# A prefetch hint for TensorE's jump out of a finished expert, and the pair counter placed ahead of the even experts' code

## The chip, the core and the metric

The kernel runs on one core of one Trainium2 chip. The metric is the device time of one execution in microseconds, from runs without a profile; the median of three is compared. Durations inside the kernel come from one further execution, the profiled one.

## What is computed

The reference is a gated cross-attention followed by a gated mixture of experts, over 4096 tokens of width 512:

```python
x = x + tanh(g_xattn) * attention(layernorm(x), ctx)          # 77 context rows per batch
x = x + tanh(g_ffn) * moe(layernorm(x))
# moe: 8 experts, top 2 of them for each token, at most 1280 tokens an expert
h  = silu(einsum('ech,ehi->eci', xe, gate_w)) * einsum('ech,ehi->eci', xe, up_w)
ye = einsum('eci,eih->ech', h, down_w) * top_g[..., None]      # inner width 2048
out = zeros_like(x).at[tok_idx].add(ye)
```

How many tokens an expert gets is known only when the kernel runs. The change touches only the expert part, and in it only TensorE's instruction stream.

## The kernel before, in words

The attention and the routing come first. Then the eight experts run one after the other. An expert's inner width of 2048 is cut into eight chunks of 256; a loop over four turns (`PAIRS`) does two chunks in each turn. Every float32 product is made of three matmuls (`three_passes`, L1286 to L1288) on operands that are split into a head and a rest. ScalarE and VectorE split the weights, form silu(gate) times up and add the down products into `y`; SyncE loads the weights; GpSimd gathers the next expert's rows and, after an expert, adds its output rows into DRAM with indirect DMAs.

TensorE's code is specialised by how many token slots an expert fills: 25 widths from 896 to 1280 in steps of 16 (`choices`), each for even and for odd experts (two buffers for the rows alternate), so 50 bodies. A body is `name` (one turn without its first blocks), `name_goes_on` (back to the next turn, L1446) and `name_ends` (the last turn is over, L1448 to L1452). All of it is code of TensorE alone (`only_pe`), laid out in memory in the order in which the `with only_pe(...)` blocks are written.

A register `pair` counts pairs of experts, a register `turn` the turns. The control flow at the border between two experts is this:

- `name` ends with the compare on `turn` (L1441) and goes to `name_ends`.
- `name_ends` waits for the next expert's rows, issues the 24 matmuls of that expert's first block (`first_block`), and jumps (L1452). An even expert jumps to `odd_expert`. An odd expert jumps to `next_pair`, which adds 1 to `pair` (L1427) and compares (L1428): on to `even_expert`, or to `last_pair` and out.
- `even_expert` and `odd_expert` (`begin`) read the next expert's count and walk a tree of compares (`by_width`, L1374). Its leaf carries a prefetch hint (L1401), which names the body that will be entered, and jumps (L1402) to `even_announced` or `odd_announced`. That issues the next 24 matmuls, walks a second tree of compares and enters the body (L1406). So the jump L1406 has a hint some 5 us ahead of it; the jump L1452 has none.

In the program text `even_expert` comes first, then `odd_expert`, then `next_pair`, `last_pair` and the 50 bodies.

Of the kernel before, what the change touches and what calls it, by code (L numbers as in the profile page):

```python
# [34 lines left out]
E = 8  # L35
# [25 lines left out]
def flamingo_layer(nc, x, ctx_in, g_xattn, g_ffn, Wq, bq, Wk, bk, Wv, bv, router, gate_w, up_w, down_w, out):  # L61
# [9 lines left out]
    with whole:  # L71
# [931 lines left out]
        with ExitStack() as ctx:  # L1003
# [272 lines left out]
            def _(pe):  # L1276
# [47 lines left out]
                def first_block(q, par, e, k, w):  # L1324

                    m = e * PAIRS + k
                    u0 = m * (2 * UNITS) + w * UNITS
                    if q == 0:
                        pe.wait_ge(w_split, m * 6 + (3 * w + 3))
                    gate_and_up(q, w, par, u0, *BLOCKS[0], UNIT[q][2], gate_done, up_done)  # L1330
                    next_rows(q, m, w)
                    if w == 1 and q == 0:
                        tally_piece(table_bank, k, e * NP + (k + NP), hot, facts)

                def rest_of_chunk(slots, par, e, k, w):

                    m = e * PAIRS + k
                    u0 = m * (2 * UNITS) + w * UNITS
                    y0 = m * (2 * ST) + w * ST
                    start = BLOCKS[1][0]  # L1340
                    third = slots - 2 * P if slots > TAIL else slots
                    for q in range(NI, NM):
                        gate_and_up(q, w, par, u0, start, third - start, UNIT[q][2], gate_done, up_done)
                        next_rows(q, m, w)
                    if slots > TAIL:
                        for q in range(NM, UNITS):
                            gate_and_up(q, w, par, u0, third, 2 * P, UNIT[q][2], tail_gate_done, tail_up_done)
                    else:
                        pe.sem_inc(tail_gate_done, NTL)
                        pe.sem_inc(tail_up_done, NTL)  # L1350
                    for t in range(MT):
                        for n, (c0, _) in enumerate(BLOCKS):
                            if c0 == t * P:
                                pe.wait_ge(h_split, u0 + (n + 1) * NI + 1)
                        if t == MT - 2:

                            pe.wait_ge(h_split, u0 + UNITS + 1)
                        down(t, w, y0, down_done)
                    for t in range(MT, ST):
                        if slots > t * P:  # L1360
                            down(t, w, y0, tail_down_done[t - MT])
                        else:
                            pe.sem_inc(tail_down_done[t - MT], 1)

                def only_pe(label):

                    return nc.body(label, valid_engines=[pe.engine])
# [14 lines left out]
                pair, turn = pe.alloc_register("pair"), pe.alloc_register("turn")  # L1382
# [3 lines left out]
                def expert_now(par):  # L1386

                    return pe.snap(pair, min_val=0, max_val=E // 2 - 1) * 2 + par

                def turn_now(least, most):  # L1390

                    return pe.snap(turn, min_val=least, max_val=most)

                def begin(par):

                    name = names[par]
                    hints = {}

                    def announce(slots):

                        hints[slots] = pe.mark_branch_hint_location()  # L1401
                        pe.br(f"{name}_announced")  # L1402

                    def enter(slots):

                        pe.br(f"{name}_{slots}").branch_hint(hints[slots])  # L1406

                    def count():

                        return pe.value_load(n_kept[0:1, bass.ds(expert_now(par), 1)], min_val=0, max_val=T)  # L1410

                    by_width(choices, count(), name, "announce", announce)
                    with only_pe(f"{name}_announced"):
                        first_block(1, par, expert_now(par), 0, 0)
                        pe.reg_mov(turn, 0)
                        by_width(choices, count(), name, "enter", enter)
# [2 lines left out]
                pe.wait_ge(xT_split, ST)  # L1419
                first_block(0, 0, 0, 0, 0)  # L1420
                pe.br("even_expert")
                with only_pe("even_expert"):
                    begin(0)
                with only_pe("odd_expert"):
                    begin(1)
                with only_pe("next_pair"):
                    pe.reg_add(pair, pair, 1)  # L1427
                    pe.br_lt(pair, E // 2, on_true="even_expert", on_false="last_pair")  # L1428
                with only_pe("last_pair"):
                    pe.br("experts_done")  # L1430
                for par in range(2):
                    for slots in choices:
                        name = f"{names[par]}_{slots}"
                        with only_pe(name):
                            e, k = expert_now(par), turn_now(0, PAIRS - 1)
                            rest_of_chunk(slots, par, e, k, 0)
                            for q in range(NI):
                                first_block(q, par, e, k, 1)
                            rest_of_chunk(slots, par, e, k, 1)
                            pe.reg_add(turn, turn, 1)  # L1440
                            pe.br_lt(turn, PAIRS, on_true=f"{name}_goes_on", on_false=f"{name}_ends")  # L1441
                        with only_pe(f"{name}_goes_on"):
                            e, k = expert_now(par), turn_now(1, PAIRS - 1)
                            for q in range(NI):
                                first_block(q, par, e, k, 0)
                            pe.br(name)  # L1446
                        with only_pe(f"{name}_ends"):
                            e = expert_now(par) + 1  # L1448

                            pe.wait_ge(xT_split, e * XE + ST)  # L1450
                            first_block(0, 1 - par, e, 0, 0)
                            pe.br(("odd_expert", "next_pair")[par])  # L1452
                nc.switch_bb("experts_done")


# [22 lines left out]
```

## Time and profile before

| | us |
|---|---|
| median of three runs | 2550.99 (2549.54 to 2551.36) |
| the profiled execution's own time | 2535.14 |
| its span, first to last instruction | 2533.4 |
| TensorE matmuls busy | 2441.4 (96% of the span) |
| VectorE busy | 1359.2 (54%) |
| ScalarE busy | 824.6 (33%) |
| GpSimd busy | 299.4 (12%) |
| mean granted TensorE clock | 0.982 |

The experts run from about 241 us to 2512 us. Times in the rows are microseconds from the start of the span unless they are marked ns. A matmul of 512 columns is shown with a duration of 0.39 us, but they are pipelined: one starts every 0.23 us. In the rows PE is TensorE's matrix unit, PEld its weight loads, and PEldq its sequencer, where branches, waits and hints are recorded; the start of an instruction there is when the sequencer came to it, which is ahead of the matmuls that are queued.

### The profile page before, as it was taken

The page shows a single profiled execution, that of the slowest core. Times are in us where ns is not written, and L with a number is a line of the kernel's source. Part 1 is how long each engine was busy: PE and PEld are TensorE (multiplying, and loading weights), DVE is VectorE, ACT ScalarE, POOL GpSimd, SP SyncE. Part 2 cuts the span into 40 slices and gives each one's busy share as a digit, 9 for nine tenths or more (in the row PEclk, how much of TensorE's full clock was granted, in tenths as well). Part 3 has the DMA queues.
Part 4 walks back from the last instruction along what each step waited for, and adds up shares of the span by engine and source line. Part 5 has one row for each costly group of instructions (what it writes and reads, how often), then busy time and mean ns, then how long its engine had stood idle before and what let it go on. Part 6 is the DMA issues. An engine that isn't in the chain of part 4 may idle for free.

```text
span 2533.4 us, 36138 instructions
## 1 busy us (share of the span) xinstructions
PE 2441.4 (96%) x12166; PEld 2063.0 (81%) x12167; DVE 1359.2 (54%) x2280; ACT 824.6 (33%) x1431; POOL 299.4 (12%) x382
## 2 busy tenths in 40 slices
PE   8975999999999999999999999999999999999996
PEld 6634888888888788888888989888888788888885
DVE  3645554555555655555455444455666555555554
ACT  3754222232223333332223222233333332333332
POOL 0213000020001200030001200003000300030002
PEclk9995999999999999999999999999999999999998
DMA  4532221142112422141212411114221512142223
GB/s 175 204 142 79 63 62 33 54 96 63 57 59 59 100 62 62 47 100 46 62 49 50 106 35 53 53 40 111 62 62 50 104 53 60 50 105 62 62 62 42
DMA packets 121728, 183.46 MB, mean 72 GB/s; under 512 B 7374, under 2 KB 73934, under 8 KB 121579
## 3 DMA queue, kind: packets, MB, share of 16 engines
q1 hardware_dynamic: 101643, 133.52, 16.8%
q0 software_dynamic: 20000, 48.77, 9.9%
q8 instruction: 57, 0.93, 0.2%
q14 instruction: 28, 0.23, 0.0%
HBM read 144.52 MB, written 40.37 MB: 73 GB/s over the span
## 4 chain that ended last, share of the span: by engine, by line
PE 87%; issue 1%; DVE 1%; ACT 1%; POOL 1%; DMA 0%; DVEq 0%; ACTq 0%; POOLq 0%
PE py L1286 10%; PE py L1288 10%; PE py L1287 10%; PE pg L1286 9%; PE pg L1287 9%; PE pg L1288 9%; PE pu L1287 9%; PE pu L1288 9%; PE pu L1286 9%; PE px L1279 2%; PE table_bank L157 1%; POOL out_dram L1113 0%; DVE hfull L1199 0%; DMA y<-xn_rows,gather_row 0%; DVE xT_rs L1191 0%
## 5 line engine op out<-in xcount | busy, mean ns | idle before, releaser
L1145 ACT ACTIVATE h_hd<-hfull 128x512 fp32r<-128x512 f32 (+1 forms) x384 | 215.3, 561 | 1109.6 <-DVE hfull L1199 1109.6
L1254 DVE TENSOR_TENSOR y<-py,y 128x512 f32<-128x512 f32 x560 | 379.4, 690 | 329.7 <-PE py L1288 325.6
L1199 DVE TENSOR_TENSOR hfull<-silu,pu 128x512 f32<-128x512 f32 (+1 forms) x384 | 228.3, 595 | 448.5 <-PE pu L1288 432.1
L1286 PE MATMUL pg<-xT_hd,wg_hd 128*128 128x512 f32 (+7 forms) x1220 | 447.7, 367 | 10.4 <-issue 6.4
L1287 PE MATMUL pg<-xT_rs,wg_hd 128*128 128x512 f32 (+7 forms) x1220 | 438.9, 360 | 0.0
L1288 PE MATMUL pg<-xT_hd,wg_rs 128*128 128x512 f32 (+7 forms) x1220 | 438.8, 360 | 0.0
L1287 PE MATMUL pu<-xT_rs,wu_hd 128*128 128x512 f32 (+7 forms) x1220 | 436.5, 358 | 0.0
L1288 PE MATMUL pu<-xT_hd,wu_rs 128*128 128x512 f32 (+7 forms) x1220 | 436.4, 358 | 0.0
L1286 PE MATMUL pu<-xT_hd,wu_hd 128*128 128x512 f32 (+7 forms) x1220 | 436.4, 358 | 0.0
L1286 PE MATMUL py<-wd_hd,h_hd 128*128 128x512 f32 x1088 | 431.3, 396 | 0.0
L1288 PE MATMUL py<-wd_hd,h_rs 128*128 128x512 f32 x1088 | 424.8, 390 | 0.0
L1287 PE MATMUL py<-wd_rs,h_hd 128*128 128x512 f32 x1088 | 424.4, 390 | 0.0
L1143 ACT ACTIVATE silu<-pg 128x512 f32<-128x512 f32 (+1 forms) x384 | 199.1, 519 | 455.6 <-PE pg L1288 451.4
L1204 DVE TENSOR_TENSOR h_rs<-hfull,h_hd 128x512 fp32r<-128x512 f32 (+1 forms) x384 | 230.0, 599 | 150.6 <-ACT h_hd L1145 150.6
L1286 PEld LDWEIGHTS pg<-xT_hd,wg_hd 128*128 128x128 f32 x1220 | 231.3, 190 | 39.4 <-issue 8.0
L1288 PEld LDWEIGHTS pg<-xT_hd,wg_rs 128*128 128x128 f32 x1220 | 231.0, 189 | 28.7
L1287 PEld LDWEIGHTS pg<-xT_rs,wg_hd 128*128 128x128 f32 x1220 | 231.4, 190 | 26.7
L1286 PEld LDWEIGHTS pu<-xT_hd,wu_hd 128*128 128x128 f32 x1220 | 229.8, 188 | 27.9
L1287 PEld LDWEIGHTS pu<-xT_rs,wu_hd 128*128 128x128 f32 x1220 | 229.8, 188 | 27.7
L1288 PEld LDWEIGHTS pu<-xT_hd,wu_rs 128*128 128x128 f32 x1220 | 229.6, 188 | 27.8
L1286 PEld LDWEIGHTS py<-wd_hd,h_hd 128*128 128x128 f32 x1088 | 204.4, 188 | 55.0 <-issue 16.0
L1288 PEld LDWEIGHTS py<-wd_hd,h_rs 128*128 128x128 f32 x1088 | 204.4, 188 | 43.7
(218 smaller groups left out, 2052.3 us busy)
## 6 DMA issues: line engine op xcount, KB each, us to landing
w_raw<-in_L_ffn_gate_w_dram SPq DMA_DIRECT2D x65, 512.0 KB, 3.6
w_raw<-in_L_ffn_up_w_dram SPq DMA_DIRECT2D x65, 512.0 KB, 3.5
w_raw<-in_L_ffn_down_w_dram SPq DMA_DIRECT2D x65, 512.0 KB, 3.7
xg<-in_x_dram SPq DMA_DIRECT2D x8, 1024.0 KB, 10.6
out_dram<-x SPq DMA_DIRECT2D x8, 1024.0 KB, 5.4
xn_rows<-xn SPq DMA_DIRECT2D x8, 1024.0 KB, 4.4
out_dram<-in_x_dram SPq DMA_DIRECT2D x1, 2560.0 KB, 17.3
xrow<-xn_rows,gather_now POOLq DMA_INDIRECT x96, 3.7
```

Source lines behind the costliest of these rows:

```text
L157: last = nc.tensor.matmul(bank[:, bass.ds(c * (ST * 4), ST * 4)], hot[:, t, :], facts[:, t, :, :].rearrange("p a c -> p (a c)"), start=(t ...
L1143: nc.scalar.activation(silu[:, 0:width], pg[b][:, 0:width], ACT.Silu).then_inc(silu_done, 1)
L1145: nc.scalar.activation(h_hd[:, it, bass.ds(c0, width)], hfull[:, 0:width], ACT.Copy)\
L1199: nc.vector.tensor_tensor(hfull[:, 0:width], silu[:, 0:width], pu[q % 2][:, 0:width], ALU.mult).then_inc(hfull_done, 1)
L1204: nc.vector.tensor_tensor(h_rs[:, it, bass.ds(c0, width)], hfull[:, 0:width], h_hd[:, it, bass.ds(c0, width)].bitcast(f32), ALU.subtract)\
L1254: nc.vector.tensor_tensor(y[:, t, :], py[t % 2][:, :], y[:, t, :], ALU.add)\
L1279: last = nc.tensor.transpose(bank[:, k, :], rows[:, k * P:(k + 1) * P], ident[:, :])
L1286: nc.tensor.matmul(dst, lhd, rhd, start=(n == 0), stop=False)
L1287: nc.tensor.matmul(dst, lhd, rrs, start=False, stop=False)
L1288: last = nc.tensor.matmul(dst, lrs, rhd, start=False, stop=(n == len(pairs) - 1))
```

## The change

`next_pair` is moved ahead of `even_expert`. The even experts' code then follows the pair counter directly in memory. Each of the 50 `_ends` blocks gets one more instruction, a prefetch hint ahead of its wait and its 24 matmuls, which names the target of the jump at the block's end: `odd_expert`, or `next_pair`. No matmul, no wait, no data movement and no work of another engine is changed.

```diff
                 pe.wait_ge(xT_split, ST)
                 first_block(0, 0, 0, 0, 0)
                 pe.br("even_expert")
+                with only_pe("next_pair"):
+                    pe.reg_add(pair, pair, 1)
+                    pe.br_lt(pair, E // 2, on_true="even_expert", on_false="last_pair")
                 with only_pe("even_expert"):
                     begin(0)
                 with only_pe("odd_expert"):
                     begin(1)
-                with only_pe("next_pair"):
-                    pe.reg_add(pair, pair, 1)
-                    pe.br_lt(pair, E // 2, on_true="even_expert", on_false="last_pair")
                 with only_pe("last_pair"):
                     pe.br("experts_done")
...
                         with only_pe(f"{name}_ends"):
                             e = expert_now(par) + 1
 
+                            away = pe.mark_branch_hint_location()
                             pe.wait_ge(xT_split, e * XE + ST)
                             first_block(0, 1 - par, e, 0, 0)
-                            pe.br(("odd_expert", "next_pair")[par])
+                            pe.br(("odd_expert", "next_pair")[par]).branch_hint(away)
```

## Rows read from the trace of the kernel before

**Rows 1.** The profile's page: the granted clock in 40 slices, the chain's shares.

```profile
PEclk9995999999999999999999999999999999999998
PE 87%; issue 1%; DVE 1%; ACT 1%; POOL 1%; DMA 0%; DVEq 0%; ACTq 0%; POOLq 0%
```

**Rows 2.** Waits of PE: waited for, us in total, times, longest us.

```profile
PE pg L1286 <- issue: 6.4, 2, 3.8
PE pg L1286 <- DVE hfull L1199: 2.4, 1, 2.4
```

**Rows 3.** PE's timeline, experts 4 to 5, then 5 to 6: start, us, last idle.

```profile
1714.25 0.39 PE L1288 MATMUL pu<-xT_hd,wu_rs 128*128 128x512 f32 x1
1718.40 0.78 PE L1286 MATMUL pg<-xT_hd,wg_hd 128*128 128x512 f32 x1 [3.77 <-issue]
...
1974.73 0.39 PE L1288 MATMUL pu<-xT_hd,wu_rs 128*128 128x512 f32 x1
1977.76 0.79 PE L1286 MATMUL pg<-xT_hd,wg_hd 128*128 128x512 f32 x1 [2.65 <-issue]
```

**Rows 4.** The jump L1452, all and singly: ns min/median/max, first and last start.

```profile
L1452 PEldq COMPARE_BRANCH  x8: 169/234/4708, 546.6 to 2509.4; - x8
...
L1452 PEldq COMPARE_BRANCH  x1: 369/369/369, 1088.2 to 1088.2; - x1
...
L1452 PEldq COMPARE_BRANCH  x1: 4708/4708/4708, 1710.4 to 1710.4; - x1
...
L1452 PEldq COMPARE_BRANCH  x1: 179/179/179, 1970.9 to 1970.9; - x1
```

**Rows 5.** The pair counter's compare L1428, all and at experts 5 to 6.

```profile
L1428 PEldq COMPARE_BRANCH  x4: 84/216/4223, 816.3 to 2509.8; - x4
...
L1428 PEldq COMPARE_BRANCH  x1: 4223/4223/4223, 1971.2 to 1971.2; - x1
```

**Rows 6.** The turn's compare L1441 at both borders; the back jump L1446, all.

```profile
L1441 PEldq COMPARE_BRANCH  x1: 218/218/218, 1707.4 to 1707.4; - x1
...
L1441 PEldq COMPARE_BRANCH  x1: 217/217/217, 1968.0 to 1968.0; - x1
...
L1446 PEldq COMPARE_BRANCH  x24: 169/174/202, 326.6 to 2448.0; - x24
```

**Rows 7.** The hint L1401, all; the hinted jump L1406, all, experts 2 and 6.

```profile
L1401 PEldq BRANCH_PREFETCH_HINT  x8: 40/45/55, 247.2 to 2244.2; - x8
...
L1406 PEldq COMPARE_BRANCH  x8: 318/482/3752, 253.4 to 2249.8; - x8
...
L1406 PEldq COMPARE_BRANCH  x1: 3752/3752/3752, 824.0 to 824.0; - x1
...
L1406 PEldq COMPARE_BRANCH  x1: 3316/3316/3316, 1982.9 to 1982.9; - x1
```

**Rows 8.** Stretches: length, PE busy (matmuls), granted clock, DMA share, GB/s.

```profile
1718.40:1725.23 6.83, 6.83 (x17) 0.55 0.94 172
828.04:834.80 6.76, 6.76 (x30) 1.00 1.04 207
```

**Rows 9.** PE's timeline at the entry jumps of experts 2 and 6.

```profile
825.24 0.39 PE L1288 MATMUL pu<-xT_hd,wu_rs 128*128 128x512 f32 x1
828.04 0.49 PE L1286 MATMUL pg<-xT_hd,wg_hd 128*128 128x496 f32 x1 [2.41 <-DVE hfull L1199]
...
1986.01 0.39 PE L1288 MATMUL pu<-xT_hd,wu_rs 128*128 128x512 f32 x1
1986.52 0.47 PE L1286 MATMUL pg<-xT_hd,wg_hd 128*128 128x464 f32 x1
```

**Rows 10.** DMA queues by stretch (whole span, 1712.5:1714, 1968:1971.9, 1971.9:1974.5): packets, MB, share of 16 engines.

```profile
q8 instruction: 57, 0.93, 0.2%
...
q0 software_dynamic: 79, 0.13, 98.1%
q8 instruction: 1, 0.02, 3.7%
...
q8 instruction: 1, 0.02, 3.0%
...
q8 instruction: 1, 0.02, 3.8%
```

## The prediction

> **What bounds the kernel now.** I read the page first. TensorE is busy for 96% of the span and the chain that ended last runs over it for 87% [rows 1]. What the other engines do is hidden unless it makes TensorE wait. So the change is worth what TensorE idles, or runs slowly, at the places it touches. I then asked for what TensorE waited for. Inside the experts there are only a few entries; the one that this change can reach is `pg` at L1286, 6.4 us in two times, with "issue" as its releaser: the profile shows nothing that it waited for [rows 2]. The timeline puts the two idles at the borders between experts 4 and 5 (3.77 us) and between 5 and 6 (2.65 us). Both stand behind the first block's 24 matmuls, that is behind the jump L1452 [rows 3].
>
> The sequencer's own records explain them. Of the eight jumps L1452, the median takes 0.234 us, but the one at 1710.4 takes 4.708 us [rows 4]. At 1970.9 the jump itself takes 0.179 us, and the compare behind it, L1428, takes 4.223 us, where the typical one takes 0.216 us [rows 4, 5]. During each of the long ones one packet of queue 8 ("instruction") moves; there are 57 in all with 0.93 MB, 16 KB each [rows 10]. So at two of seven borders the target's code is not on the engine and is fetched while the sequencer stands still. TensorE has about 4 us of queued matmuls, so it idles for less than the jump lasts.
>
> An idle has a second price. Behind the 3.77 us idle the granted clock falls: from 1718.40 to 1725.23 TensorE starts 17 matmuls at a clock of 0.55, that is near 1.2 GHz. At full clock, 2.4 GHz, a stretch of 6.76 us holds 30 [rows 8]. The slow stretch loses 13 matmuls of 0.23 us, 3.0 us. The 2.65 us idle is followed by the same. The 2.41 us idle at 825.62 is not: rows 8 show 1.00 right behind it [rows 8, 9].
>
> **The hint, at the border 4 to 5.** It stands at the top of `_ends`, behind L1441. L1441 comes at 1707.4 and takes 0.2 us, the jump L1452 comes at 1710.4 [rows 4, 6]; with 0.2 us for the register work between them the hint is 2.6 us ahead. If it starts the fetch at once, the code arrives 2.6 us earlier. The jump still waits for about 4.7 - 2.6 = 2.1 us. TensorE's idle falls from 3.77 to 1.2 us. That is well under the 2.41 us that left the clock alone, so the slow stretch goes too: 2.6 + 3.0 = 5.6 us. Bounds: nothing, if the hint isn't acted on before the jump; 3.77 + 3.0 = 6.8 us, if the idle goes whole.
>
> **The hint and the moved counter, at the border 5 to 6.** Here the counter's code was present and the even experts' code was not. With the counter directly ahead of `even_expert` one fetch brings both, unless a block's edge falls between them, and the hint asks for it just behind L1441 at 1968.0, 2.8 us ahead of the compare at 1971.2 [rows 5, 6]. The 2.65 us idle would go. But something is late next. The jump L1406 into expert 6's body takes 3.316 us although it is hinted, as does expert 2's, 3.752 us [rows 7]. It costs nothing now: the matmuls before it run at the slow clock, so their queue lasts until 1986.4, and TensorE idles 0.1 us there [rows 9]. At full clock the 24 matmuls start at 1977.76 - 2.65 = 1975.1 and are done in 5.6 us, at 1980.7. The entry jump's release moves by the same 2.65 us, so the next matmul starts at 1986.52 - 2.65 = 1983.9. A new idle of 3.1 us stands there. Expert 2 shows such an idle, 2.41 us (the waits name VectorE's `hfull` for it, but the jump L1406 ends at 827.8, just before the matmul at 828.04). So this border gives 2.65 us, and loses 3.0 us again if the clock falls behind the new idle. Of the rows, 2.65 us made it fall and 2.41 us did not; 3.1 us is beyond both, so I take the fall: -0.3 us. Bounds: -0.3 and +2.65 us; up to 5.6 us if the entry jump doesn't stall in the new layout.
>
> A second doubt there: at 1968 to 1971.9 another code packet moves, before the one that ends the stall [rows 10]. If fetches go one at a time, the hinted one starts behind it and gains under 1 us. Then the 2.65 us idle and its slow stretch stay, and the border gives nothing; this lies inside the bounds.
>
> **The rest of the change.** Eight hints of 0.045 us each [rows 7] are 0.4 us of the sequencer; it runs some 4 us ahead of the matmuls, and that hides them; uncovered they cost 0.4 us. At the other five borders before the end the jump takes 0.169 to 0.369 us, so there is nothing to fetch and nothing to win. The moved counter makes the first jump to `even_expert` a real one, 0.2 us once, hidden by the same queue. Every body shifts by some tens of instructions, as each of the 50 end blocks grows by one. Where the blocks' edges then fall is not in the trace. This I bound by rows at both ends: one stalled jump less or one more, 2.4 to 3.8 us of idle, and 3.0 us of clock with it when the idle is long. I take zero.
>
> The sum: 5.6 - 0.3 = 5.3 us. The profiled execution would go from 2535.14 to 2529.8 us. The median of the timed runs is 15.9 us above the profiled one; I take the difference over as it is: 2550.99 - 5.3 = 2545.7 us.
>
> The Trainium skill (Runtime: NRT & Kernel Launch, Instruction fetch mechanics) says that a taken branch to a target outside the current two pages forces a fetch before execution goes on. By that rule all seven jumps between experts would stall like the one at 1710.4, and the hint would save 7 x 2.6 = 18 us. The trace disagrees: the jump at 1088.2 takes 0.369 us, and the 24 back jumps L1446 over whole bodies take 0.17 to 0.20 us [rows 4, 6].
>
> **Rivals.**
> 1. *The hint does nothing ahead of its own jump.* It may need something, such as the passing of a block's edge, before the fetch starts, and behind it stand only straight matmuls. For: at experts 2 and 6 the hint L1401 stood 5.5 us ahead and the jump still took 3.752 and 3.316 us [rows 7]. Against: the other six hinted jumps took 0.32 to 0.66 us. Time: 2551 us. The variant in which the hint helps at neither border but the layout removes one stall gives 2545.
> 2. *Both borders gain, and the entry jumps come on time.* The layout also moves what makes experts 2 and 6 stall: 5.6 + 5.6 + 2.4 = 13.6 us, 2537.4 us. For: only two of eight are late. Against: nothing in the change is aimed at them.
> 3. *Slower: the shifted code and the early fetch make other entry jumps late.* The place is L1406 of the six experts that enter in 0.32 to 0.66 us now. The store of code is limited, since blocks must be fetched again at all; an early fetch or another edge can put a body's first block outside it. Price: 2.4 to 3.8 us of idle each, and 3.0 us of clock from about 2.5 us of idle on: 5.4 to 6.8 us. It decides from the second such jump when the hint works (2545.7 + 2 x 6 = 2557.7), and from the first when it doesn't (2551 + 6 = 2557).
> The Trainium skill (Advanced Engine Details and Errata, ISA Cache) gives TensorE's instruction cache as 128 KB. A fetch of 16 KB [rows 10] would then displace an eighth of it; no row here shows its size.
>
> **How the numbers follow.** The forecast has 0.42, its own range is -8.5 to -4 us. Rival 1 has 0.25, rival 2 has 0.13, rival 3 has 0.17; 0.03 is left for what the skill's rule would give, and for the unknown. What a measurement of this kernel can tell from no change is about 0.2%, 5.1 us. The forecast lies just beyond that, so I count 0.31 of its 0.42 as faster and 0.11 as the same. Faster: 0.31 + 0.13 + 0.05 from rival 1's variant and the rest = 0.49. Same: 0.11 + 0.23 = 0.34. Slower: 0.17. The range takes in rivals 1 and 2 and the lower end of rival 3: 2536 to 2556 us.
>
> **What would show it.** Right: L1452 near 1710 takes about 2 us, a packet of queue 8 moves between the hint and the jump, the idle there is near 1.2 us, and the clock stays at 1.00 behind it. Near 1971 no long L1428, but an idle of about 3 us at expert 6's entry with a slow stretch behind it. Wrong in its first step: a new long L1452 with its packet only behind the jump. Wrong in the layout: L1406 over 3 us at experts other than 2 and 6, or not at these.

## The result, and the profile after

The kernel after takes 2530.09 us in the median of nine runs (2527.05 to 2534.79). The kernel before takes 2546.35 us in nine (2532.84 to 2551.36). The ratio is 0.9947, with a 95% interval from 0.9927 to 0.9968: 13.5 us faster, between 8.1 and 18.6. A second comparison of the same two kernels gave 0.9943 [0.9925, 0.9960]. The forecast was 5.3 us, and its range ended at 2536. The direction was right; the size is more than twice what I said. (The two medians lie 16.3 us apart; the nine times of the kernel before fall into two groups, four up to 2536.9 us and five from 2546.35 us on, so its median says little by itself.)

The two profiled executions differ by less, 2535.14 against 2527.05 us, 8.1 us; the spans by 8.3.

The page of the kernel after has the clock row of before unchanged [rows 1]; 40 slices are too coarse for stretches of 7 us. The waits of TensorE (us in total, times, longest us) show more [rows 2]:

```profile
PE pg L1286 <- DVE hfull L1199: 4.1, 3, 1.5
PE pg L1286 <- issue: 1.8, 2, 1.3
PE pu L1288 <- issue: 0.7, 1, 0.7
```

Between 250 us and the last expert's end no idle is longer than 1.5 us. The jump out of an expert's loop is now L1453, its hint L1450, the counter's compare L1424. One view for each line (ns min/median/max, first and last start us), all and then singly at the borders 4 to 5 and 5 to 6 [rows 4, 5]:

```profile
L1453 PEldq COMPARE_BRANCH  x8: 198/322/2588, 548.8 to 2501.4; - x8
...
L1450 PEldq BRANCH_PREFETCH_HINT  x1: 45/45/45, 1708.8 to 1708.8; - x1
L1453 PEldq COMPARE_BRANCH  x1: 2340/2340/2340, 1711.5 to 1711.5; - x1
...
L1450 PEldq BRANCH_PREFETCH_HINT  x1: 45/45/45, 1964.3 to 1964.3; - x1
L1453 PEldq COMPARE_BRANCH  x1: 2222/2222/2222, 1966.8 to 1966.8; - x1
...
L1424 PEldq COMPARE_BRANCH  x4: 77/83/4898, 818.7 to 2504.1; - x4
```

The jump at the border 4 to 5 fell from 4.7 to 2.3 us. At 5 to 6 the long compare is gone, and the jump takes 2.2 us. (The 4.9 us of L1424 are its last one, behind the last expert: only matmuls that are queued already still start, and the chain that ends last runs over GpSimd's scatter-adds there.) The queues between hint and jump at the two borders (1708.8:1711.5, 1964.3:1966.8) show the fetched piece of code under way before the jump is issued [rows 10]:

```profile
q8 instruction: 1, 0.02, 2.4%
...
q8 instruction: 1, 0.02, 4.7%
```

TensorE's timeline at both borders and at expert 6's entry (start, us, last idle), and the clock behind two of them [rows 3, 8, 9]:

```profile
1717.07 0.49 PE L1286 MATMUL pg<-xT_hd,wg_hd 128*128 128x512 f32 x1 [1.37 <-DVE hfull L1199]
...
1971.46 0.49 PE L1286 MATMUL pg<-xT_hd,wg_hd 128*128 128x512 f32 x1 [0.49 <-issue]
...
1978.69 0.47 PE L1286 MATMUL pg<-xT_hd,wg_hd 128*128 128x464 f32 x1 [1.49 <-DVE hfull L1199]
```

```profile
1717.07:1723.90 6.83, 6.83 (x31) 5.85 (x32) 2.60 (x3) 1.92 (x4) 5.92 (x4) 1.00 1.00 163
1978.69:1985.52 6.83, 6.83 (x33) 6.15 (x34) 2.60 (x3) 2.30 (x5) 3.60 (x3) 1.00 1.00 224
```

In a stretch the last three columns are granted clock, DMA share and GB/s. 31 matmuls start where 17 did, at a clock of 1.00 instead of 0.55. The third change is one that I didn't forecast, the jumps into the bodies [rows 7], all and those of experts 0, 2 and 6:

```profile
L1406 PEldq COMPARE_BRANCH  x8: 307/523/3253, 253.3 to 2241.8; - x8
...
L1406 PEldq COMPARE_BRANCH  x1: 3088/3088/3088, 253.3 to 253.3; - x1
...
L1406 PEldq COMPARE_BRANCH  x1: 3032/3032/3032, 825.9 to 825.9; - x1
...
L1406 PEldq COMPARE_BRANCH  x1: 3253/3253/3253, 1975.1 to 1975.1; - x1
```

Expert 0's took 0.32 us before and costs idles of 1.2 and 0.7 us now.

The account of this pair: border 4 to 5, 3.77 - 1.37 = 2.4 us and the slow stretch's 3.0; border 5 to 6, 2.65 - 0.49 = 2.2 us and 3.0; expert 6's entry 0.12 - 1.49 = -1.4; expert 2's entry 2.41 - 1.34 = 1.1; expert 0's entry -1.9. The sum is 8.4 us, the spans say 8.3. So this pair of executions is explained, and 5 us of the 13.5 us are not in it.

### The profile page after: what moved, and what is told of

Read it like the earlier page. It is cut to its first block, busy times and chain, and to the rows that moved or that the text cites. A ratio compares the mean times of both kernels' runs of the same rounds, so it can differ in the third digit from the quotient of the medians.

```text
span 2525.1 us, 36154 instructions
## 1 busy us (share of the span) xinstructions
PE 2435.8 (96%) x12166; PEld 2057.4 (81%) x12167; DVE 1358.7 (54%) x2280; ACT 824.6 (33%) x1431; POOL 300.5 (12%) x382
## 4 chain that ended last, share of the span: by engine, by line
PE 88%; issue 1%; DVE 1%; ACT 1%; POOL 1%; DMA 0%; DVEq 0%; ACTq 0%; POOLq 0%
PE py L1286 10%; PE py L1288 10%; PE py L1287 10%; PE pg L1286 9%; PE pg L1287 9%; PE pu L1288 9%; PE pg L1288 9%; PE pu L1287 9%; PE pu L1286 9%; PE px L1279 2%; PE table_bank L157 1%; POOL out_dram L1113 0%; DMA y<-xn_rows,gather_row 0%; DVE hfull L1199 0%; DVE xT_rs L1191 0%
## 5 line engine op out<-in xcount | busy, mean ns | idle before, releaser
L1286 PE MATMUL pg<-xT_hd,wg_hd 128*128 128x512 f32 (+7 forms) x1220 | 445.1, 365 | 7.3 <-DVE hfull L1199 4.1
L1286 PE MATMUL pu<-xT_hd,wu_hd 128*128 128x512 f32 (+7 forms) x1220 | 435.3, 357 | 0.0
L1286 PE MATMUL py<-wd_hd,h_hd 128*128 128x512 f32 x1088 | 430.6, 396 | 0.0
L1286 PEld LDWEIGHTS pg<-xT_hd,wg_hd 128*128 128x128 f32 x1220 | 229.9, 188 | 36.4 <-DVE hfull L1199 5.3
L1286 PEld LDWEIGHTS pu<-xT_hd,wu_hd 128*128 128x128 f32 x1220 | 229.2, 188 | 27.8
L1286 PEld LDWEIGHTS py<-wd_hd,h_hd 128*128 128x128 f32 x1088 | 204.2, 188 | 55.3 <-issue 16.0
```

Of the source, the lines that this page charges most:

```text
L1286: nc.tensor.matmul(dst, lhd, rhd, start=(n == 0), stop=False)
```

## The experiments

There are two questions: which part of the change pays, and where the timed runs of the kernel before get their further 5 us. The first four experiments ran on one chip, against 35 runs of the kernel before there.

**The kernel before again.** No edit.

> The kernel before, unchanged, against itself: it shows how far two runs of the same program lie apart, which the other runs of this call are read against. Known so far: its nine timed runs lie in two groups, three to four near 2534 us and five near 2549 us, its profiled execution at 2535.14 us; the nine of the kernel after lie between 2527.1 and 2534.8. Theory A (the groups are a run's own state of the fetches: the same borders stall, but in some executions one or two more, with their slow-clock stretches of 3.0 us each): ratio 1.000 with an interval of 0.3% or more on each side, single runs again spread over 15 us, and the profile again with the long jumps at the borders 4 to 5 and 5 to 6 (idles of 3.77 and 2.65 us). Theory B (the groups belong to a chip or a moment, not to the program): the runs of this call lie within 3 us of each other.

Ratio 1.0002 [0.9983, 1.0021]; twelve runs from 2533.8 to 2548.2. The profiled one took 2542.28 us, and its long waits are not those of [rows 4, 5]. The counter's compare, and the one long jump, at the border 0 to 1:

```profile
L1428 PEldq COMPARE_BRANCH  x4: 67/4480/4717, 822.7 to 2517.4; - x4
...
L1452 PEldq COMPARE_BRANCH  x1: 4122/4122/4122, 548.2 to 548.2; - x1
```

Three compares of over 4 us (borders 1 to 2, 3 to 4, 5 to 6) instead of one, a long jump at 0 to 1, none at 4 to 5. The spread of 14 us is theory A's, and theory B (within 3 us) falls. But the borders that stall are others, which theory A did not have.

**The parts.** The hint alone:

```diff
+                            away = pe.mark_branch_hint_location()
                             pe.wait_ge(xT_split, e * XE + ST)
...
-                            pe.br(("odd_expert", "next_pair")[par])
+                            pe.br(("odd_expert", "next_pair")[par]).branch_hint(away)
```

> The hint on the jump out of a finished expert's loop alone; the counter stays behind the odd experts' compares. Theory A (the hint is what pays, the counter's place is nothing): the code packet moves between the hint and the jump at both stalled borders, the idles there are under 1.5 us, no half-speed stretch behind them, time within 2 us of the kernel after (ratio 0.995 to the kernel before). Theory B (hint and move are both needed: the hint at the border 5 to 6 brings the counter's code, the compare's target stays missing): the border 4 to 5 gains as in the kernel after, about 5.6 us, and a long compare of about 4 us stays at the border 5 to 6 with an idle over 2 us and 3.0 us of slow clock: 5 to 6 us slower than the kernel after. Theory C (only the layout counts): near the kernel before.

The counter's move alone:

```diff
+                with only_pe("next_pair"):
+                    pe.reg_add(pair, pair, 1)
+                    pe.br_lt(pair, E // 2, on_true="even_expert", on_false="last_pair")
                 with only_pe("even_expert"):
...
-                with only_pe("next_pair"):
-                    pe.reg_add(pair, pair, 1)
-                    pe.br_lt(pair, E // 2, on_true="even_expert", on_false="last_pair")
```

> The counter directly ahead of the even experts' compares, without the hint. Theory A (the hint pays): both long waits are back, a jump of 4 to 5 us at the border 4 to 5 and one of 4 us at the border 5 to 6, idles of 2.6 to 3.8 us with half-speed stretches of about 6.8 us behind them: the time of the kernel before, within 2 us. Theory B (layout: where the code's blocks fall decides which jumps stall, and the move shifts them): fewer than two such idles, 5 us or more faster than the kernel before.

And the kernel after with its hint directly ahead of the jump:

```diff
-                            away = pe.mark_branch_hint_location()
                             pe.wait_ge(xT_split, e * XE + ST)
                             first_block(0, 1 - par, e, 0, 0)
+                            away = pe.mark_branch_hint_location()
```

> The kernel after with the same instructions in number, but the hint directly ahead of its jump, behind the first block's matmuls instead of in front of them: the code lies almost as in the kernel after and the hint has no lead. Theory A (the lead pays): jumps of 4 to 5 us at both borders, idles of 2.6 to 3.8 us with slow stretches, the time of the kernel before, some 8 us or more above the kernel after. Theory B (layout): idles and time of the kernel after, within 2 us.

Measured, as ratios to the kernel before: hint alone 0.9984 [0.9964, 1.0004], 2529.4 to 2542.9 us; move alone 0.9976 [0.9958, 0.9995], 2530.0 to 2541.2; late hint 0.9968 [0.9950, 0.9986], 2528.3 to 2537.6. The interval of the hint alone takes in no change. By the means of the runs, with 2542.4 us for the kernel before, the hint is worth 5.0 us and the move 6.5; both together are worth 12.3 us in each of the two comparisons (2543.0 - 2530.6 and 2541.6 - 2529.3). Within the few us that the intervals leave, they add up. Jump and counter's compare in the hint alone, then in the move alone, then the jump with the late hint:

```profile
L1453 PEldq COMPARE_BRANCH  x8: 197/264/2232, 548.2 to 2505.4; - x8
L1428 PEldq COMPARE_BRANCH  x4: 67/224/4531, 818.0 to 2505.7; - x4
```

```profile
L1452 PEldq COMPARE_BRANCH  x8: 169/293/5674, 549.7 to 2512.6; - x8
L1424 PEldq COMPARE_BRANCH  x4: 67/74/4658, 819.4 to 2512.9; - x4
```

```profile
L1453 PEldq COMPARE_BRANCH  x8: 201/316/5006, 549.8 to 2508.9; - x8
```

The hint without the move halves the jump and leaves a compare of 4.5 us, as theory B had it: it names the counter's code, not the even experts'. The move without the hint leaves jumps of 5.7 and 4.1 us at the two borders, as theory A had it, but no long compare before the end, and still its mean, 2535.9 us, is not that of the kernel before. Eleven of its twelve runs take less than 2538.1 us; the hint alone has six of twelve above that. So the runs fit that the move takes away the executions with several long compares, and the hint shortens the jumps in all; this is read from the times, as the move alone was profiled once. Both theories had tied the time to one execution's waits. A hint with no lead leaves a jump of 5.0 us, and the mean is 3 to 4 us above the kernel after (2533.7 against 2530.6 and 2529.3). That is what the lead seems to be worth; but they stand in different comparisons, and the intervals of their ratios overlap. It has one long jump out, at the border 3 to 4, where theory A expected two. That its gain of 8.7 us is more than the move's 6.5 is within the uncertainty of a few us.

**More executions of the kernel before.** No edit, one profile each.

> One more execution of the kernel before with its profile. Two are known: border stalls of over 4 us at 2 of 7 borders (span 2533.4 us) and at 4 of 7 (span 2540.5 us), partly at other borders. Theory A (chance of the execution): the set of stalled borders differs again, and the span follows their number, some 3 to 5 us for each. Theory B (the first profile is typical of the kernel): again the borders 4 to 5 and 5 to 6, and no other. In both, the entry jumps of experts 2 and 6 take over 3 us.

> A fourth execution of the kernel before with its profile, for the number of stalled borders. Known: 2 of 7 (2535.1 us), 4 of 7 (2542.3 us), 2 of 7 (2536.0 us). Theory A (single runs from 2531 to 2552 us are executions with 0 to 6 stalled borders): a time near 2534 us shows one or two, near 2542 four, near 2550 five or six. Theory B (the spread has another source, such as TensorE's clock or the phase before the experts): the number of jumps over 3.8 us at borders doesn't follow the time.

> A further execution of the kernel before with its profile, for the executions of 2545 to 2553 us that the timed runs hold. Four are known: 2535.1, 2536.0 and 2538.3 us with two long waits at borders (jump at 4 to 5, compare at 5 to 6), 2542.3 us with four, three of them compares into the even experts' code. Theory A (the moved counter takes away the long compares, which come in one to three of three borders): a time over 2545 us shows three long compares and a long jump or two with slow-clock stretches; one near 2535 us shows the two known ones. Theory B (the slow executions have another source): the same two long waits at any time, and the rest somewhere else, such as the part before the experts.

> As the fifth execution of the kernel before: theory A expects the number of waits over 3.8 us at borders, with the slow-clock stretches behind them, to follow the time from execution to execution (about 2531 us with one, 2535 with two, 2542 with four, 2550 with five or more); theory B expects two at any time.

> As the fifth and sixth execution: theory A expects the count of long waits at borders and of slow-clock stretches to follow the time; theory B expects two at any time.

Their times: 2536.0, 2538.3, 2534.1, 2550.4 and 2535.8 us. Four of the five show the two known waits again; I had expected the set to vary more, and the third execution alone spoke for theory B. The sixth, at 2550.4 us, has those of the execution at 2542.3: a jump at the border 0 to 1 and three compares. Its compare L1428, all and singly, the jump, two waits, and a stretch behind the border 5 to 6:

```profile
L1428 PEldq COMPARE_BRANCH  x4: 67/4629/4992, 822.4 to 2525.7; - x4
...
L1428 PEldq COMPARE_BRANCH  x1: 4812/4812/4812, 822.4 to 822.4; - x1
...
L1428 PEldq COMPARE_BRANCH  x1: 4992/4992/4992, 1399.2 to 1399.2; - x1
...
L1452 PEldq COMPARE_BRANCH  x1: 4069/4069/4069, 548.1 to 548.1; - x1
```

```profile
PE pg L1286 <- issue: 9.2, 3, 3.8
PE pg L1286 <- DVE hfull L1199: 6.7, 2, 3.5
```

```profile
1989.00:1996.00 7.00, 6.35 (x16) 5.02 (x17) 2.54 (x3) 2.18 (x3) 5.95 (x4) 0.53 0.94 142
```

It also idles 3.7 us once inside expert 4, from 1414.7 us on, in code without a jump; there too one packet of queue 8 moves during the idle. So the kernel before has two patterns of border waits. In the first a jump at 4 to 5 and a compare at 5 to 6 are long; in the second a jump at 0 to 1 and three compares. Where profiled, the first gives 2534 to 2538 us (five executions), the second 2542 and 2550. Of its 102 runs timed in the comparisons here, 36 took under 2539.5 us and 66 more. The count of waits alone is not enough for the time (both of the second pattern have four at borders), so half of theory A's expectation fell. What does follow the time is all idle of TensorE over 0.38 us between 250 and 2505 us (without one of 0.54 us in each turn of expert 0, which every execution has), plus half of the time at half speed (granted clock 0.50) there, from the trace's clock records:

```
execution (one each)          own time   idle   half speed   own time - idle - half/2
before, first                  2535.1     8.8      13.7        2519.5
before, second (4 waits)       2542.3    15.7      10.2        2521.5
before, third                  2536.0    11.3       6.8        2521.3
before, fourth                 2538.3    11.2      10.2        2522.0
before, fifth                  2534.1    10.7       3.4        2521.8
before, sixth (4 waits)        2550.4    19.7      20.5        2520.5
before, seventh                2535.8    10.7       6.8        2521.7
after, first                   2527.1     6.6       0.0        2520.4
after, second                  2532.0     9.5       0.0        2522.6
early hint                     2528.4     7.1       0.0        2521.4
225 further on                 2534.8     8.1       6.8        2523.4
225 further on, early hint     2522.7     0.0       2.2        2521.6
```

The 2.2 us of the last row are the ends of slow stretches before and behind the experts, which reach into the window. The last column stays within 2519.5 to 2523.4 us while the times span 28; the four executions that are not in the table (hint alone, move alone, late hint, early hint with the counter's old place) give 2521.7, 2520.4, 2520.3 and 2519.3. So nothing else of more than some 4 us decides between these executions. The Trainium skill (TensorE: Matmul & The Clock Gate, Terms) prices a throttled stretch at its length times the share of the clock that is held back, half here; by that rule the column should be flat, and the traces agree: a straight fit over all sixteen gives 1.03 us of time for 1 us of idle, and 0.43 us for 1 us at half speed, near the rule's 0.5.

This closes the account, as an estimate. Idle plus half of the half-speed time is 14.6 us on average over the five executions of the first pattern, and 25.4 us over the two of the second. Mixed as 36 to 66, by the times, that is 21.6 us. The two executions of the kernel after average 8.0 us. The difference, 13.6 us, is near the 12.3 us of the means.

**After again, an earlier hint, and the code shifted.** On a second chip:

> The kernel after, unchanged, against the kernel before. The first comparison gave 0.9947 [0.9927, 0.9968]; the parts gave 0.9984 (hint alone), 0.9976 (counter moved, no hint) and 0.9968 (after's code, hint with no lead). Theory A (borders stall at random: 2 of 7 in one execution of the kernel before, 4 of 7 in another; with lead and moved counter each such jump lasts 2.3 us instead of 4.1 to 4.7): ratio 0.993 to 0.997 again, every jump at a border under 2.5 us, no half-speed stretch between 300 and 2500 us, and a spread of the single runs of some 8 us against the 20 us of the kernel before. Theory B (the first comparison was lucky; the parts' 0.997 is the size): 0.997 or more, and at least one idle over 2 us with a slow stretch behind it.

```diff
+                            away = pe.mark_branch_hint_location()
                             rest_of_chunk(slots, par, e, k, 1)
...
-                            away = pe.mark_branch_hint_location()
                             pe.wait_ge(xT_split, e * XE + ST)
```

> The kernel after with the hint on the jump out of the loop placed ahead of the last part of every turn, tens of microseconds before the jump in place of 2.6 us; it is issued in each of the four turns. Theory A (lead is what is missing: after a hint the code packet comes 1.6 to 2.5 us later): the jumps of 2.2 to 2.3 us at borders fall to under 0.4 us, the idles of 0.5 to 1.4 us at borders go, 1 to 2 us faster than the kernel after. Theory B (fetched code is held for a few packets only; the body's own packets that follow displace it): jumps of 4 to 5 us are back, idles of 2.5 to 3.8 us, 5 us or more slower than the kernel after.

```diff
                 pe.br("even_expert")
+                with only_pe("fill"):
+                    for _ in range(224):
+                        pe.sem_inc(tail_gate_done, 1)
+                    pe.br("last_pair")
                 with only_pe("next_pair"):
...
-                    pe.br_lt(pair, E // 2, on_true="even_expert", on_false="last_pair")
+                    pe.br_lt(pair, E // 2, on_true="even_expert", on_false="all_done")
...
+                with only_pe("all_done"):
+                    pe.br_lt(pair, E, on_true="last_pair", on_false="fill")
```

> The kernel after with 225 instructions that are never run in front of the counter and the even experts' compares, so that all code behind them lies 225 instructions further on. In the kernel after the jump into the body takes 3.0 to 3.3 us at experts 0, 2 and 6, which each leave a jump of 0.2 us between hint and next block, and 0.3 to 0.6 us at the five others, whose jump behind the hint takes 0.33 us or more. Theory A (a hint is acted on when the code leaves the stretch it stands in, and an edge of stretches lies between the hints of experts 4 and 0; code is fetched in packets of 16 KB, 256 instructions of 64 bytes, so the shift puts all even hints in front of an edge): the jump behind every even hint takes over 0.3 us, the entry jumps of experts 0, 2 and 6 take under 0.7 us, the idles of 1.2 to 1.5 us behind them go: 3 to 5 us faster than the kernel after. Theory B (the hint is lost for another reason, for instance the short jump right behind it): the same three entry jumps take over 3 us again, time of the kernel after.

After again: 0.9943 [0.9925, 0.9960], 2526.3 to 2532.0 us, with no jump over 2.4 us at a border and no half speed from 250 us to the last expert's end: theory A. The early hint: 0.9948 [0.9930, 0.9966], 2525.3 to 2530.4. Shifted: 0.9963 [0.9943, 0.9982], 2524.9 to 2538.4. Jump out and jump in, of after again:

```profile
L1453 PEldq COMPARE_BRANCH  x8: 197/324/2366, 550.2 to 2506.2; - x8
L1406 PEldq COMPARE_BRANCH  x8: 318/468/4084, 254.4 to 2246.1; - x8
```

of the early hint, with the hints:

```profile
L1453 PEldq COMPARE_BRANCH  x8: 182/243/314, 550.4 to 2503.0; - x8
L1406 PEldq COMPARE_BRANCH  x8: 412/611/4452, 254.6 to 2243.2; - x8
L1439 PEldq BRANCH_PREFETCH_HINT  x32: 31/33/50, 294.6 to 2477.2; - x32
```

and of the shifted code (L1459 the jump out, L1456 its hint):

```profile
L1459 PEldq COMPARE_BRANCH  x8: 201/1845/5033, 548.3 to 2508.9; - x8
L1406 PEldq COMPARE_BRANCH  x8: 392/484/980, 255.1 to 2249.1; - x8
...
L1456 PEldq BRANCH_PREFETCH_HINT  x1: 45/45/45, 1084.6 to 1084.6; - x1
L1459 PEldq COMPARE_BRANCH  x1: 5033/5033/5033, 1087.1 to 1087.1; - x1
...
L1456 PEldq BRANCH_PREFETCH_HINT  x1: 50/50/50, 1393.6 to 1393.6; - x1
L1459 PEldq COMPARE_BRANCH  x1: 3876/3876/3876, 1396.1 to 1396.1; - x1
```

The early hint takes every long jump at a border away, as its theory A said. The gain expected on the kernel after, 1 to 2 us, can't be told in the ratios; 2.0 us on the median is as expected. Between expert 4's last hint at 1681.1 and the jump at 1713.5 no packet of queue 8 moves, yet the jump takes 0.31 us: the code was on the engine. The shift puts all entry jumps under 1.0 us, near what its theory A said (0.7 us at experts 0, 2 and 6; expert 6's took 0.79), and the jump right behind each of the entry's hints takes 0.33 us or more. But the edge of stretches that I supposed is not shown by that, only that the place of the code decides. And two of its jumps out last 5.0 and 3.9 us in spite of hints 2.5 us ahead. Between hint and jump no packet of queue 8 moves there; it comes 2.6 and 1.6 us after the jump began, as without a hint. That cost it the gain: 3 to 5 us faster than the kernel after were expected, and it is 2.5 us slower on the mean.

**The two together, and the early hint with the old place of the counter.**

> Two earlier edits together: 225 instructions that are never run in front of the counter and the even experts' compares (alone: all entry jumps under 1.0 us, but jumps at the borders of 5.0 and 3.9 us in spite of the hint), and the hint on the jump out of the loop ahead of the last part of every turn (alone: no jump at a border over 0.32 us, but entry jumps of 3.0 to 4.5 us at experts 0, 2 and 6). Theory A (the two places are independent): all jumps at borders under 0.5 us and all entry jumps under 1.0 us; of the 9.4 us of idles over 0.38 us that the second execution of the kernel after shows between 245 and 2500 us about 8 go: span near 2522 us, ratio to the kernel before 0.991 to 0.993, 3 us or more faster than the kernel after. Theory B (the engine's store of code is a fixed size: what stays there for one place is missing at another): one or more jumps of over 3 us remain somewhere between 245 and 2500 us, and the time is that of the kernel after, 2527 to 2530 us.

> The kernel before with the hint on the jump out of the loop ahead of the last part of every turn, and the counter left behind the odd experts' compares. At an odd expert's end the hint names the counter's code; the even experts' compares lie 340 instructions ahead of it. Theory A (a hint works for the piece of code it names): no jump L1453 over 0.5 us, but long compares of 4 us or more into the even experts' code at one to three of the borders 1 to 2, 3 to 4 and 5 to 6, as in the kernel before: time 2533 to 2540 us, ratio 0.997 or so. Theory B (the early hint alone is enough, the counter's place is nothing): no such compare over 1 us, ratio 0.995 as in the kernel after with the early hint.

The first is the last two diffs in one kernel, the second the early hint's diff in the kernel before. Together: median 2521.52 us (2520.4 to 2523.9, six runs), 0.9911 [0.9884, 0.9938]. That is theory A, though one jump out takes 1.3 us (0.5 expected) and one entry jump 1.1 us (1.0 expected); neither leaves an idle. Its waits of TensorE hold one entry at L1286, the wait for the first expert's rows; its jumps out, the counter's compares and the entry jumps:

```profile
PE pg L1286 <- DVE xT_rs L1191: 1.4, 1, 1.4
```

```profile
L1459 PEldq COMPARE_BRANCH  x8: 183/314/1314, 550.5 to 2497.3; - x8
L1428 PEldq COMPARE_BRANCH  x4: 81/86/227, 820.3 to 2497.9; - x4
L1406 PEldq COMPARE_BRANCH  x8: 307/453/1099, 257.4 to 2237.3; - x8
```

All its runs lie under all those of the kernel after (2526.3 and up), though on another chip. The kernel before differs by only 1.3 us on the mean between the comparisons (2541.6 to 2543.0), so it beats both kernels.

With the counter in its old place the early hint gives 0.9969 [0.9947, 0.9992] and two groups of runs, 2527.7 to 2532.2 and 2538.5 to 2543.7. The jumps are short and a long compare is left, as in theory A:

```profile
L1453 PEldq COMPARE_BRANCH  x8: 182/243/308, 546.1 to 2504.7; - x8
L1428 PEldq COMPARE_BRANCH  x4: 89/228/4583, 815.7 to 2505.0; - x4
```

The wide spread comes with the counter's old place: the runs of before, hint alone and early hint alone spread by 13 to 21 us. With the counter moved they spread by 3.5 to 11, but for the shifted code with its two long jumps (13.5).

## Why the prediction was wrong in its size

- *TensorE's idles and slow stretches at code fetches are what the change can win*: right; the flat column leaves no more than some 4 us for anything else.
- *Border 4 to 5, 5.6 us*: right. The idle is 1.37 us (said 1.2), the jump 2.3 us (said 2.1), the packet moves ahead of the jump, the clock stays at 1.00. Measured 5.4 us.
- *Border 5 to 6, -0.3 us*: wrong; 2.2 + 3.0 - 1.4 = 3.8 us. The entry idle came as said, but it is 1.49 us, not 3.1, in this execution (2.47 and 2.79 in two others). I moved the entry jump by the idle alone. In the kernel before, the slow matmuls held the sequencer up too: from the end of the long compare, at 1975.4, to the entry jump at 1982.9 it took 7.5 us, after the change 6.1 us (1969.0 to 1975.1). The third execution of the kernel before, with the same long compare and no slow stretch behind it, took 6.3 us there. And I took a clock fall as certain at 3.1 us, from two rows; at 2.47 and 2.79 us the clock stayed.
- *"At the other five borders before the end the jump takes 0.169 to 0.369 us, so there is nothing to fetch and nothing to win"*, and with it *"I take the difference over as it is"*: this is the step that failed most. It took one profiled execution for all. The median before, 2550.99 us, was 15.9 us above that execution. I saw this and carried it through as a constant. In the kernel after the same difference is 3.0 us (2530.09 - 2527.05). It was stall: 29.9 us of idle and lost clock (half of the half-speed time) in the execution at 2550.4 us, against 15.7 in the one I read. Long compares stood at three borders in two executions of seven, and with the counter moved none stands between two experts in any of the six such kernels profiled; I had priced the move together with the hint at a single border, at -0.3 us.
- *The rest, 0*: the shifted code did make one more entry jump late, expert 0's, 1.9 us. That is rival 3's mechanism, at a third of its price and with no slow stretch. It comes with the moved counter, not with the hint: expert 0's entry jump takes 3.0 to 3.2 us in all five executions with the counter moved and no further shift, and 0.3 to 0.4 us in all nine with the counter in its old place.
- *Rival 1* is false for the jumps out in the kernel after, and true at three of its eight entries, where the packet of queue 8 starts only 0.6 to 0.8 us after the jump, and at two of the jumps out in the shifted code. *Rival 2*'s sum, 13.6 us, is near what was measured, for another reason: both borders gain, but the entry jumps stay late, and the missing part comes from the second pattern.

Open: why an execution takes one pattern or the other, and why the counter's place next to the odd experts' code brings the second; what keeps some hints from being acted on; and why most single profiles show the quicker pattern while most timed runs don't.

## What to carry to other kernels

When the profiled execution lies well under the median of the timed runs, the profile doesn't show all that the time holds: profile several executions before pricing a change by its stalls. A prefetch hint must name the code that is run, so a small block that only jumps on should lie against its target; and a hint given in every turn of a long loop left jumps of 0.2 to 0.3 us here, where one given 2.6 us ahead left up to 2.4 us (2.0 us of the median, not clear of the noise by itself). A hint must be judged by its jump's duration in the trace, since the same hint did nothing at some places of the code.

## What the runs showed of the hardware

The length of an idle alone didn't decide whether the granted clock fell behind it. After 3.77 us with the late hint it stayed, after 1.90 us in the same execution it fell; the two stretches of that trace:

```profile
1403.00:1410.00 7.00, 7.00 (x34) 6.05 (x34) 2.61 (x3) 2.11 (x4) 5.17 (x3) 1.00 1.00 180
1984.80:1991.60 6.80, 6.80 (x26) 5.97 (x27) 1.92 (x2) 2.09 (x3) 3.87 (x2) 0.76 1.04 193
```

Between 250 and 2500 us no idle under 1.9 us was followed by a fall.

TensorE keeps more code than two pieces of 16 KB. With the early hint queue 8 moves four packets of 16 KB in the first turn of expert 4 (1400.5 to 1471 us, first line). From 1471 to 1715 us it moves none, over the three other turns, some 900 instructions each, and the jump to other code behind them (the other two lines, which are all the queues that moved anything):

```profile
q8 instruction: 4, 0.07, 0.4%
...
q1 hardware_dynamic: 7968, 9.44, 13.1%
q0 software_dynamic: 822, 2.21, 4.5%
```

The Trainium skill (Advanced Engine Details and Errata, ISA Cache) gives 128 KB for TensorE but only two lines of 16 KB; by that rule each turn of that body would fetch again. The trace disagrees with the two lines, and says nothing against 128 KB.
